# Small products of a tile of ones between TensorE's stages in the first group and the last two iterations

## The edit

A helper `hold(n, b)` issues n products of `ones` with `ones` (128x128 by 128 columns, bf16) into bank b. It waits for nothing and signals nothing. It is called ahead of the first projection (60), between the stages of the first iteration (bank 7, which is in no use there), and between the stages of the last two iterations (bank 1, which is in no use there). The middle iterations get none.

```diff
@@ -660,48 +660,65 @@
                 pe.wait_ge(kk_done, g + 1)
                 project_tok("fv", kk, fwv, g)
 
+            def hold(n, b):
+
+                for _ in range(n):
+                    mm(bank[b][:, 0:P], ones[:, :], ones[:, :], start=True, stop=True)
+
             def both(g0, g1, g2):
                 a, b, c = (g is not None for g in (g0, g1, g2))
                 n = a and not final(g0)
                 n0 = g0 + 1 if n else None
                 if a:
                     scores(0, g0)
+                    if first(g0): hold(30, 7)
                 if c:
                     turn_rstd(g2)
                 if b:
+                    if not a: hold(20, 1)
                     turn_xa(g1)
                 if a:
                     scores(1, g0)
-                if b:
+                    if first(g0): hold(30, 7)
+                if b:
+                    if not a: hold(40, 1)
                     maa(g1)
                 if a:
                     turn_max(g0)
-                if b:
+                    if first(g0): hold(4, 7)
+                if b:
+                    if not a: hold(24, 1)
                     mixes(g1)
                 if a:
                     scores_T(0, g0)
-                if c:
+                    if first(g0): hold(28, 7)
+                if c:
+                    if not b: hold(36, 1)
                     w_out(g2)
                 if b:
                     proj("v", 2, wv, g1)
                 if a:
                     scores_T(1, g0)
+                    if first(g0): hold(28, 7)
                 if b:
                     proj("k", 1, wk, g1)
                     proj("r", 3, wr, g1)
                 if c:
+                    if not b: hold(60, 1)
                     turn_xc(g2)
                 if b:
                     decay1(g1)
                 if a:
                     attend(0, g0)
                 if b:
+                    if not a: hold(20, 1)
                     decay2(g1)
                 if a:
                     attend(1, g0)
                 if n:
                     q_proj(n0)
                 if c:
+                    if not b: hold(40, 1)
                     ffn_key(g2)
                 if a:
                     turn_att(g0)
@@ -713,19 +730,24 @@
                     k_proj(0, n0)
                     v_proj(0, n0)
                 if c:
+                    if b and not a: hold(60, 1)
+                    if not b: hold(8, 1)
                     ffn_recept(g2)
                 if n:
                     v_proj(1, n0)
                 if b:
+                    if not a: hold(8, 1)
                     bonus_sum(g1)
                     v_centred(g1)
                 if a:
                     turn_norm(g0)
                 if c:
+                    if not b: hold(8, 1)
                     ffn_value(g2)
                 if n:
                     k_proj(1, n0)
                 if b:
+                    if not a: hold(30, 1)
                     y_sum(0, g1)
                 if a:
                     mlp_up(0, g0)
@@ -733,14 +755,17 @@
                     mlp_up(2, g0)
                     mlp_up(3, g0)
                 if b:
+                    if not a: hold(110, 1)
                     y_sum(1, g1)
                 if a:
                     mlp_down(0, g0, range(FC // 2))
                 if b:
+                    if not a: hold(8, 1)
                     y_centred(g1)
                 if a:
                     mlp_down(0, g0, range(FC // 2, FC))
                 if b:
+                    if not a: hold(20, 1)
                     variance(g1)
                 if a:
                     mlp_down(1, g0, range(FC // 2))
@@ -748,6 +773,8 @@
                 if b:
                     gate_proj(g1)
 
+            pe.wait_ge(setup, 8)
+            hold(60, 7)
             q_proj(0)
             k_proj(0, 0)
             v_proj(0, 0)
```

## What the kernel has to compute

```python
# layer 0: cross-attention of 64 latents on 64 context tokens and themselves, then an MLP
kv = (concat([ctx, x], 1) @ kv_w + kv_b)              # 16 heads of 16
attn = softmax(where(mask, q @ kmat.T / DH, -inf))
out = rmsnorm((attn @ v) @ out_w + out_b + x, postnorm_w)
x = gelu(out @ mlp_w1 + mlp_b1) @ mlp_w2 + mlp_b2 + x
# layer 1: a recurrent mixer with 32 heads of 8, then a gated feed-forward
xa = ln(x); sx = shift(xa) - xa
mw, mk, mv, mr, mg = tanh((xa + sx * maa_x) @ maa_w1) @ maa_w2
w = exp(-exp(time_decay + tanh(xw @ decay_w1) @ decay_w2)); r, k, v, g = projections
s_new = k v^T + w * s;  y = r @ (faaaa * k v^T + s)     # a scan over 64 tokens
x = x + (groupnorm(y) * g) @ Wo.T
xc = ln(x); x = x + sigmoid(xr2 @ fWr.T) * (relu(xk2 @ fWk.T)**2 @ fWv.T)
```

## Where the time went without the edit

| what | value |
|---|---|
| median of 3 runs | 636.57 us (635.93 to 638.13) |
| the profiled execution, its own time | 637.73 us |
| span of the profiled execution | 635.9 us |
| busy: TensorE products | 530.2 us, 83% of the span |
| busy: VectorE, ScalarE, GpSimd | 403.0, 270.1, 307.4 us |
| VectorE's fill of `ones` ends / constants for the first product arrive | 3.35 us / 9.96 us |
| first product of TensorE starts | 11.14 us |
| the pair of exponentials that TensorE waits for, twice in the first group | 2.13 us each |
| TensorE idle ahead of the second half of `y_sum`, last but one iteration | 8.63 us |

### One profiled run, no edit

How to read it: one execution, slowest core, us unless ns; L and a number is a source line. 1 busy time by engine, 2 the same in 40 slices (tenths; PEclk the granted TensorE clock), 3 DMA queues, 4 the chain that set the end, 5 groups by cost and what they waited for, 6 DMA issues and landing times.

```text
span 635.9 us, 12886 instructions
## 1 busy us (share of the span) xinstructions
PE 530.2 (83%) x5112; PEld 433.5 (68%) x5112; DVE 403.0 (63%) x683; ACT 270.1 (42%) x528; POOL 307.4 (48%) x276
## 2 busy tenths in 40 slices
PE   2678879997999799979998999979997969585354
PEld 2567868776878688768876787768786848363133
DVE  2303264957597749773997469675977597449642
ACT  3125335534554365534454365445544544340112
POOL 3010027732793179606871479327932693149400
PEclk9758959997999899988999699979998979787558
DMA  8801006100600150023302050206010600051000
GB/s 287 282 2 58 2 1 142 51 1 1 135 2 24 52 126 6 0 74 62 70 0 74 7 125 0 74 3 133 2 34 1 134 1 19 0 110 23 16 0 18
DMA packets 21030, 34.16 MB, mean 54 GB/s; under 512 B 2816, under 2 KB 17408, under 8 KB 20864
## 3 DMA queue, kind: packets, MB, share of 16 engines
q1 hardware_dynamic: 20336, 33.21, 20.0%
q10 hardware_dynamic: 656, 0.43, 0.2%
HBM read 14.79 MB, written 2.10 MB: 27 GB/s over the span
## 4 chain that ended last, share of the span: by engine, by line
PE 44%; POOL 17%; DVE 15%; issue 10%; ACT 6%; DMA 5%; SPq 1%; ACTq 0%; POOLq 0%; DVEq 0%
POOL kv L1094 9%; PE quad L518 9%; PE bank L357 5%; POOL kv L1073 4%; DMA kv<-v_sb 4%; DVE kv L1288 4%; PE bank L376 4%; PE quad L462 3%; PE bank L549 3%; PE quad L465 3%; DVE nmax L1179 2%; PE bank L535 2%; DVE kv L1284 2%; PE quad L507 2%; PE bank L599 2%
## 5 line engine op out<-in xcount | busy, mean ns | idle before, releaser
L1288 DVE TENSOR_TENSOR_SCAN kv<-w_sh,kv 128x512 f32<-128x512 f32 x64 | 119.5, 1888 | 3.3 <-POOL kv L1073 2.2
L1094 POOL TENSOR_TENSOR kv<-r,kv 128x512 f32<-128x512 f32 x64 | 104.4, 1646 | 22.9 <-DVE kv L1288 22.9
L1079 POOL TENSOR_TENSOR kv<-kv,xa 128x512 f32<-128x512 f32 x32 | 37.0, 1180 | 94.2 <-DVE kv L1253 94.2
L518 PE MATMUL quad<-w,prob_T 128*128 128x256 f32 x256 | 60.2, 384 | 0.0
L518 PEld LDWEIGHTS quad<-w,prob_T 128*128 128x128 f32 x256 | 47.4, 190 | 14.7 <-issue 9.2
L794 ACT ACTIVATE prob_T<-quad,mask_col 128x1024 f32<-128x1024 f32 x32 | 33.9, 1110 | 47.7 <-PE quad L465 47.7
L1056 POOL TENSOR_TENSOR vare<-mv,eps 128x2 f32<-128x2 f32 x16 | 3.2, 201 | 88.7 <-DVE mv L1227 88.7
L1073 POOL TENSOR_TENSOR kv<-k,kv 128x504 f32<-128x504 f32 x32 | 45.1, 1431 | 0.0
L1253 DVE SCALAR_TENSOR_TENSOR kv<-bank,cols,sx 128x256 f32<-128x256 f32 x64 | 25.8, 476 | 28.2 <-PE bank L549 28.2
L1179 DVE TENSOR_REDUCE nmax<-quad 128x8 f32<-128x1024 f32 x32 | 37.6, 1218 | 4.9 <-PE quad L442 4.9
L1237 DVE TENSOR_TENSOR xr<-xc 128x512 f32<-128x512 f32 x8 | 5.5, 692 | 51.2 <-ACT xc L823 51.2
(11 more groups left out here) (195 smaller groups left out, 1302.8 us busy)
## 6 DMA issues: line engine op xcount, KB each, us to landing
kv<-v_sb SPq DMA_DIRECT2D x64, 255.5 KB, 4.9
h_T<-in_h_T SPq DMA_DIRECT2D x8, 512.0 KB, 4.8
x_tok<-in_x SPq DMA_DIRECT2D x8, 256.0 KB, 4.1
out<-o SPq DMA_DIRECT2D x8, 256.0 KB, 2.2
mask_i<-in_mask SPq DMA_DIRECT2D x8, 128.0 KB, 4.3
w<-in_w SPq DMA_DIRECT2D x1, 1024.0 KB, 11.2
sel<-in_sel SPq DMA_DIRECT2D x1, 512.0 KB, 7.9
rows<-in_rows ACTq DMA_DIRECT2D x1, 384.0 KB, 4.8
```

Of the source, the lines that this page charges most:

```text
L518: last = mm(psum(f"mlp{t}")[:, 0:C], hid[:, k, t * P:(t + 1) * P], w2[:, k, :], start=k == 0, stop=k == FC - 1)
L1079: tt(m, m, xa[:, :, :, 1:L + 1].rearrange("p h b l -> p (h b) l"), add).then_inc(mixed_done, 1)
L1094: tt(states, r1[:, :, :, :].rearrange("p h b l -> p (h b) l"), states, mult).then_inc(rs_done, 1)
L1288: nc.vector.tensor_tensor_scan(states, w_sh[:, :, :, :].rearrange("p h b l -> p (h b l)"), states, 0.0, mult, add).then_inc(state_done, 1)
```

## Measured

New time over old: 0.969, so faster.

| | median us | executions (range) | ratio to before, 95% interval |
|---|---|---|---|
| before | 637.35 | 4 (635.93 to 643.0) | |
| changed | 617.5 | 4 (615.37 to 624.11) | 0.969 [0.959, 0.979] |

A forecast was written before the change was run, and what follows sets the result against it. One chain through all engines, with TensorE at the lower clock after waits, was taken as the bound; 2.0, 9.3, 4.3 and 7.2 us made 23 us of gain, less 3, for 616.5 us, range 610 to 626.

The forecast's parts named there:

- an allowance of 3: Taken off the 23 us gain: products beginning at the lower clock overrun their wait, and the attention may lose the clock.
- The first projections, forecast 2.0 us: At the kernel's start: gain of 2.0 us if the first projections ran at full clock; the first twelve took 2.93 us.
- The first group, forecast 9.3 us: First group: gain of 9.3 us, half of 11.35 us at clock 0.50 plus half of the slow pieces on both sides.
- the halves that were counted: First group: half of 11.35 us of slow TensorE work and half of the slow pieces on both sides, together 9.3 us.
- The last but one iteration, forecast 4.3 us: Up to 560 us: gain of 4.3 us, half of 4.75 us and of the 3.75 us product behind it.
- The end, forecast 7.2 us: Gain of 7.2 us: half of 6.11, half of 8.13 less 3.2 of gate product, half of the feed-forward key.
- The attention that might lose the clock: Attention with its 18 columns may lose the full clock again; one of two reasons for taking off 3 us.
- The middle, forecast 0: Iterations between the first group and the last two: they get no fillers, and the sum has no term for them.
- The other side that was named, 653 us: Fillers don't lift the clock, overrun nearly every wait by half and add some 17 us: 653 us; slower given 0.05.
- The price of a filler: Each filler of 128 columns: estimated 0.06 to 0.07 us at full clock, 0.13 at the lower.

## Afterwards

### Why the prediction held, and where its terms were off

**What makes the kernel faster.** The main cause is TensorE's clock in the filled stretches. Before, the 128 attention records of the first group took 7.02 us at a granted clock of 0.50, and take 3.91 at 1.00; the output product of the last iteration went from 3.78 to 1.95 us. With fillers of one column by one column in the same places, even with 2.1 times as many of them so that they occupied TensorE about as long in these waits, these took 6.35 and 3.78 us, and the kernel 636.3 us against 639.3 before. So it is work of the array in the waits that counts. The forecast of 616.5 us was 1 us from the measured 617.5, from 23 us of gain less an allowance of 3. That it came so close is luck in part: where 20 us were forecast, the filled stretches of the profiled execution gave 17.4, and the interval of the measured ratio, 0.959 to 0.979, spans gains of 13 to 26 us.

**The first projections, forecast 2.0 us: missed in the profiled execution.** The 60 products ahead of them brought 0.1 us there: they ended at 9.09 us, the operands came at 11.28, and the twelve records of the first projection took 2.84 us, against 2.93 before. The forecast took it that the clock would still be up behind them. With 98 instead of 60 the twelve took 1.50 us. Yet with the same 60 and only the last iterations' fillers left out they were fast, too, although 3.02 us of idle lay between. So 2.0 us is the size of a case that comes in some executions and not in others, and what decides between them is not shown. The profile's granted clock reads 1.00 for 11.14 to 14.06 us of the kernel before, while the records there take as long as at 0.50 later; durations decide here, and the forecast went by them. The Trainium skill ("TensorE: Matmul & The Clock Gate", Part 1: The HAM clock gate) warns that the trace's clock events on trn2 have been seen to be unreliable; this stretch agrees.

**The first group, forecast 9.3 us: 8.9.** From the first scores to the MLP it took 33.60 us (21.04 to 54.64) instead of 42.52 (21.13 to 63.65). All the halves that were counted came: score products, attention, the next query projection.

**The last but one iteration, forecast 4.3 us: 4.75 gained, 3.55 kept.** From the variance product that ends the last full iteration to the decay product it took 24.6 us instead of 29.4. To the second half of the sum over the state, some 30 us later, the gain was 3.55. In between stand GpSimd's wait for the spreading copies of v and the scan. GpSimd waited for these copies for 7.23 us in the changed kernel, and for 6.03 with the last iterations' fillers alone, where all of the 4.75 us was kept; it went on 5.47 us behind the decay product in the changed kernel, 4.36 before and 4.27 with those fillers alone. The forecast named nothing behind 560 us; what those copies take was the missing term, up to 1.2 us. Why they landed later in the one execution stays open.

**The end, forecast 7.2 us: 4.8 in the profiled execution.** The clock was low again at 578 us, behind 110 products (6.32 us) and 2.45 us of idle: it was 1.00 up to 578.0 us, 0.51 in the microsecond behind and 0.58 from 578.3 to 582.0, and products took 1.93, 1.27 and, at 588 us, 1.08 us that take 1.06, 1.12 and 0.66 at full clock. So 110 were too few for this wait at the full clock. With the fillers of the last two iterations alone, and with 98 at the start, the clock had fallen one step earlier, in the product ahead of the 110. These then began slow, took 7.39 and 7.49 us and left 0.85 us idle, and the product behind them was fast (1.06 and 1.07 us). That more than 110 would have kept the clock in the changed kernel, too, is likely from this and not shown. The 36 products at 589.05 began at the low clock and took 3.43 us in a wait that was 2.64 before, so the output product started 4.14 us behind the transpose instead of 3.75. That overrun is what the allowance of 3 us was for. With the fillers of the last two iterations alone the same code had the full clock behind the 110, and the whole last stretch was 11.4 us shorter than before, which is the sum of 4.3 and 7.2 that was forecast. In the profiled execution the four terms together gave 17.4 of 22.8 us, 5.4 less, where 3 were allowed, and the cause is not mostly the overrun: it is that the clock is not up behind every wait in every execution.

**The attention that might lose the clock** was rightly named: it kept it in the changed kernel (3.91 us) and lost it with 98 products at the start (4.40 us, and 3.78 instead of 1.99 us for the product behind).

**The middle, forecast 0.** It was 4.2 us shorter in the profiled execution, without any instruction changed. With the fillers of the first group alone it took 402.6 us and before 400.7, so that is not the fillers' doing. Most of it is how often the clock is low behind a wait of each iteration: the first mixer product took 1.7 to 2.1 us in four of six iterations before, and in one of six in the changed kernel. In the third of them, with these rows of the kernel before and the changed one, the iteration took 68.05 us with the slow product and 65.80 with the fast:

```profile
281.47 2.07 PE L535 MATMUL bank<-bonus,maa_w 128*128 128x256 f32 x4 [1.21 <-DVE bonus L1243]
```

```profile
271.00 1.13 PE L535 MATMUL bank<-bonus,maa_w 128*128 128x256 f32 x4 [1.22 <-DVE bonus L1270]
```

The three iterations in which this product differs make up 4.05 of the 4.2 us. It is not the only such place: with the fillers of the first group alone the sixth iteration took 66.97 us and before 64.75, both with a fast first product. Executions of the kernel before ran from 628.25 to 643.53 us on one chip, with a mean granted clock from 0.907 down to 0.877. So two spans alone would have overstated the change by some 5 us; the medians, 19.85 us apart, are nearer to the 17.4 us of the filled stretches.

**The other side that was named, 653 us,** needed fillers that don't lift the clock and overrun their waits. Fillers that didn't lift it existed, the narrow ones, and cost 642.0 us with one of them in place of each wide one; they were too short to overrun.

**The price of a filler,** estimated at 60 to 70 ns at full clock and 130 at the lower, was 57 ns (110 in 6.32 us) at full clock, and 95 on average where they began at the lower one (60 in 5.69 us, 36 in 3.43). The Trainium skill ("TensorE: Matmul & The Clock Gate", Part 1: The HAM clock gate) gives 55.6 ns for back-to-back products of 128 columns at full clock, and about 25 ns as the least for narrow ones; the traces agree with 57 and 26 ns (231 in 5.98 us).

### What to carry to other kernels

Where one chain runs through all engines and the product behind each wait takes twice its usual time at a granted clock of 0.50, products with real columns in an unused bank bring most of the doubling back: 6 to 11 us of stretches of 64 and 99 us here. Count them to end just before the wait does at the full clock (110 that left 2.45 us of it idle had slow products behind them, and where 0.85 us was left they were fast), and look at what they cost where they begin at the low one; only length isn't enough, as narrow ones of the same length gave nothing in those stretches. Compare such kernels by many executions and by stretches: what the clock does in the part that isn't changed was worth 4 us between two profiles here.

### What the runs showed that was not expected

The same instructions with nearly the same waits ran at either clock. The first projections were slow 2.19 us after the last of 60 fillers and fast 3.02 us after it; the first half of the sum over the state in the last but one iteration began behind 30 fillers and 2.08 or 2.09 us of idle in each case, and took 1.07 us in the changed kernel, 1.49 with 98 at the start and 1.59 with the fillers of the last two iterations alone. The Trainium skill ("TensorE: Matmul & The Clock Gate", Part 1: The HAM clock gate) says that the switch depends on where the free-running monitor stands when the work begins, so that equal kernels differ from run to run; these runs agree. An attention of 128 records with 18 columns each held the full clock in one execution (3.91 us) and lost it in another (4.40 us), behind the same 28 fillers.
